# New slots for the dense jobs of a transformer block with differential attention, and a second residual buffer

## What was changed

The tables of slots are new: each dense job of many matmuls has an odd slot of its own, away from the value products and the output transposes; the fourth down product goes to slot 27 and both value projections to 29 and 31. The vector engine reads the results of the first transposes, of the output projection and of the down product one slot later than before, and `HELD` follows. The rotations, casts and norms get other slots, and GpSimd's second norm stands ahead of the rotations in a slot and the head normalisation behind them, now at the fourth slot of each eight and not the sixth. The second residual `x2` has two buffers, used in turn, each with its own semaphore for the store. The store and the writes of the rotated parts move in the list of the DMA queue. In the prologue two sums use the output bank in place of banks 2 and 3.

```diff
-X1T_LAG = 1
+X1T_LAG = 2
 AT_LAG = 2
-X1T_AT = (7, 8)
-QK_AT = (9, 11, 13, 15)
-AT_AT = (18, 19)
+X1T_AT = (6, 8)
+QK_AT = (11, 13, 15, 19)
+AT_AT = (17, 18)
 OP_AT = (21, 23)
-X2T_AT = (31, 33)
-A_AT = (35, 39, 43, 47, 53, 59)
-B_AT = (37, 41, 45, 51, 55, 61)
-DN_AT = (3, 4, 5, 6)
-V_AT = (29, 62)
-LN1_AT = (1, 3, 4)
-LN2_AT = (23, 27, 28)
-ROPE_AT = {13: (0, 6), 18: (6, 11), 20: (11, 14), 24: (14, 16)}
-CAST_AT = {18: (0, 1), 24: (2, 3)}
+X2T_AT = (30, 32)
+A_AT = (35, 39, 45, 49, 53, 59)
+B_AT = (37, 43, 47, 51, 55, 61)
+DN_AT = (3, 5, 7, 27)
+V_AT = (29, 31)
+LN1_AT = (0, 2, 3)
+LN2_AT = (24, 27, 27)
+ROPE_AT = {14: (0, 6), 20: (6, 11), 27: (11, 14), 33: (14, 16)}
+CAST_AT = {21: (0, 1), 33: (2, 3)}
...
-HELD = {"S": 1.0, "ST": 0.9, "OT": 1.5, "MT": 1.4, "X1T": 1.6, "QK": 1.4, "V": 1.4, "AT": 2.5, "OP": 1.5, "X2T": 2.5, "A": 2.5,
-        "B": 1.5, "DN": 1.5}
+HELD = {"S": 1.0, "ST": 0.9, "OT": 1.5, "MT": 1.4, "X1T": 2.5, "QK": 1.4, "V": 1.4, "AT": 2.5, "OP": 2.5, "X2T": 2.5, "A": 2.5,
+        "B": 1.5, "DN": 2.5}
...
-        x2 = sb("x2", [P, NT, E], F32)
+        x2 = sb("x2", [P, 2, NT, E], F32)
...
-                    if down and k == 1:
+                    if down and k == 4:
                         sp.wait_ge(down_used, NT * (i - 1))
-                        sp.dma_start(out_v[i - 2], x2[:, :, :]).then_inc(out_stored, 16)
+                        sp.dma_start(out_v[i - 2], x2[:, i % 2, :, :]).then_inc(out_stored[i % 2], 16)
...
-                        if k == 2:
+                        if k == 3:
                             write_parts(0, i + 1)
-                        if k == 3:
+                        if k == 4:
                             write_parts(1, i + 1)
-                        if k == 4:
                             for q in range(4):
                                 load_stack(i + 1, q)
...
-                            if t == OP_AT[h] + 1:
+                            if t == OP_AT[h] + 2:
                                 residual(i - 1, h)
-                            if t == OP_AT[h] + 2:
+                            if t == OP_AT[h] + 3:
                                 dve.wait_ge(post_used, NPOST * (i - 1) + POST_USED["OP", h] + 1)
-                                ln_stats(1, x2, i - 1, [2 * h, 2 * h + 1])
+                                ln_stats(1, x2[:, (i - 1) % 2], i - 1, [2 * h, 2 * h + 1])
...
-                        for cat, name, n in jobs_at(t - 1, i):
+                        for cat, name, n in jobs_at(t - 2, i):
                             if name == "DN":
                                 finish(i - 2, n)
...
-                    if t % 8 == 5 and (att if k >= 2 else post):
-                        out_normalise(*job_batch("att", "OT", k, i))
                     if pre and t == LN1_AT[2]:
                         layer_norm(0, x_pre, x1n, i + 1)
+                    if post and t == LN2_AT[2]:
+                        layer_norm(1, x2[:, (i - 1) % 2], x2n, i - 1)
                     if pre and t in ROPE_AT:
                         rope_ops(i + 1, *ROPE_AT[t])
-                    if post and t == LN2_AT[2]:
-                        layer_norm(1, x2, x2n, i - 1)
+                    if t % 8 == 3 and (att if k >= 2 else post):
+                        out_normalise(*job_batch("att", "OT", k, i))
```

More of the change, by code:

```diff
@@ L71, in _place @@
     JOBS.setdefault(t, []).append(job)
-X1T_LAG = 1
+X1T_LAG = 2
 AT_LAG = 2
-X1T_AT = (7, 8)
-QK_AT = (9, 11, 13, 15)
-AT_AT = (18, 19)
+X1T_AT = (6, 8)
+QK_AT = (11, 13, 15, 19)
+AT_AT = (17, 18)
 OP_AT = (21, 23)
-X2T_AT = (31, 33)
-A_AT = (35, 39, 43, 47, 53, 59)
-B_AT = (37, 41, 45, 51, 55, 61)
-DN_AT = (3, 4, 5, 6)
-V_AT = (29, 62)
-LN1_AT = (1, 3, 4)
-LN2_AT = (23, 27, 28)
-ROPE_AT = {13: (0, 6), 18: (6, 11), 20: (11, 14), 24: (14, 16)}
-CAST_AT = {18: (0, 1), 24: (2, 3)}
+X2T_AT = (30, 32)
[7 more added lines that the diff above has]
+CAST_AT = {21: (0, 1), 33: (2, 3)}
+for _k in range(QUADS):
+    _place(8 * _k + 1, "att", "OT", _k)
+    _place(8 * _k + 2, "att", "MT", _k)
 for _c in range(EC):
@@ L94 @@
     _place(V_AT[_h], "pre", "V", _h)
-for _k in range(QUADS):
-    _place(8 * _k + 1, "att", "OT", _k)
-    _place(8 * _k + 2, "att", "MT", _k)
 for _n in range(2):
@@ L109 @@
 LAST_JOBS = {}
-for _t, _jobs in JOBS.items():
+for _t, _jobs in sorted(JOBS.items()):
     for _cat, _name, _n in _jobs:
@@ L121 @@
 ORDER = [job for t in sorted(JOBS) for job in JOBS[t]]
-HELD = {"S": 1.0, "ST": 0.9, "OT": 1.5, "MT": 1.4, "X1T": 1.6, "QK": 1.4, "V": 1.4, "AT": 2.5, "OP": 1.5, "X2T": 2.5, "A": 2.5,
-        "B": 1.5, "DN": 1.5}
-POOL_OF = {}
-SHARED = (0, 1, 2, 3, 4, 5, 6)
+HELD = {"S": 1.0, "ST": 0.9, "OT": 1.5, "MT": 1.4, "X1T": 2.5, "QK": 1.4, "V": 1.4, "AT": 2.5, "OP": 2.5, "X2T": 2.5, "A": 2.5,
+        "B": 1.5, "DN": 2.5}
 def _banks():
@@ L137, in _banks @@
             for name, n in items:
-                x = min(POOL_OF.get(name, SHARED), key=lambda x: free[x])
+                x = min(range(7), key=lambda x: free[x])
                 bank[name, n] = x
@@ L275, in build @@
         shift_loaded = [sem(f"shift_loaded{n}") for n in range(2)]
-        out_stored = sem("out_stored")
+        out_stored = [sem(f"out_stored{n}") for n in range(2)]
         consts = sem("consts")
@@ L486, in _ @@
             iteration(B + 1, False, False, False, True)
-            sp.wait_ge(out_stored, 16 * B)
+            for n in range(2):
+                sp.wait_ge(out_stored[n], 16 * (B // 2))
         @block.tensor
@@ L627, in _ @@
             for c in range(EC):
-                mm = pe.matmul(banks[2][:, :], ones[:, :], raw[:, c, :], start=(c == 0), stop=(c == EC - 1))
+                mm = pe.matmul(o_bank[:, :], ones[:, :], raw[:, c, :], start=(c == 0), stop=(c == EC - 1))
             mm.then_inc(qk_sum_ready, 1)
@@ L634, in _ @@
             pe.wait_ge(abs_done, 6)
-            pe.matmul(banks[3][:, 0:5], ones[:, :], abs_sums[:, 0:5], start=True, stop=True).then_inc(scale_ready, 1)
+            pe.matmul(o_bank[:, 0:5], ones[:, :], abs_sums[:, 0:5], start=True, stop=True).then_inc(scale_ready, 1)
             pe.wait_ge(vo_split, 2)
@@ L847, in residual @@
                     dve.wait_ge(ld_xres, 16 * b + 16)
-                    wait(dve, out_stored, 16 * b)
-                dve.scalar_tensor_tensor(out=x2[:, 2 * h:2 * h + 2, :],
+                    wait(dve, out_stored[b % 2], 16 * (b // 2))
+                dve.scalar_tensor_tensor(out=x2[:, b % 2, 2 * h:2 * h + 2, :],
                                          in0=banks[BANK["OP", h]][:, :].rearrange("p (n e) -> p n e", n=2),
@@ L875, in finish @@
                 dve.wait_ge(down_ready, NT * b + n + 1)
-                dve.scalar_tensor_tensor(out=x2[:, n, :], in0=banks[BANK["DN", n]][:, 0:E], scalar=out_scale[:, 0:1],
-                                         in1=x2[:, n, :], op0=ALU.mult, op1=ALU.add).then_inc(down_used, 1)
+                dve.scalar_tensor_tensor(out=x2[:, b % 2, n, :], in0=banks[BANK["DN", n]][:, 0:E], scalar=out_scale[:, 0:1],
+                                         in1=x2[:, b % 2, n, :], op0=ALU.mult, op1=ALU.add).then_inc(down_used, 1)
             def iteration(i, att, pre, post, down):
@@ L963, in _ @@
             dve.wait_ge(qk_sum_ready, 1)
-            dve.tensor_reduce(qk_l1[:, :], banks[2][:, :].rearrange("p (s n) -> p s n", s=2), AX.X, ALU.max).then_inc(qk_unit, 1)
+            dve.tensor_reduce(qk_l1[:, :], o_bank[:, :].rearrange("p (s n) -> p s n", s=2), AX.X, ALU.max).then_inc(qk_unit, 1)
             dve.wait_ge(qk_unit, 1)
@@ L996, in _ @@
             cos, sin = cos_sin[:, 0, :], cos_sin[:, 1, :]
-            for side, room in enumerate((x2, x_res)):
+            for side, room in enumerate((x2[:, 0], x_res)):
                 even, odd, rot = raw[:, 2 * side, :], raw[:, 2 * side + 1, :], roped_even[:, side, :]
@@ L1015, in _ @@
             dve.wait_ge(scale_ready, 1)
-            dve.tensor_scalar(unscale[:, 0:2], banks[3][:, 3:5], 1.0 / HALF_SUM, FLOOR, ALU.mult, ALU.max).then_inc(vo_unit, 1)
+            dve.tensor_scalar(unscale[:, 0:2], o_bank[:, 3:5], 1.0 / HALF_SUM, FLOOR, ALU.mult, ALU.max).then_inc(vo_unit, 1)
             dve.wait_ge(vo_unit, 1)
@@ L1026, in _ @@
             dve.tensor_tensor(neg_lam[:, :], neg_lam[:, :], lam_e[:, 0:1], ALU.subtract).then_inc(lam_done, 1)
-            dve.tensor_scalar(scales[:, :], banks[3][:, 0:3], 1.0 / (HIDDEN * E), None, ALU.mult).then_inc(setup, 1)
+            dve.tensor_scalar(scales[:, :], o_bank[:, 0:3], 1.0 / (HIDDEN * E), None, ALU.mult).then_inc(setup, 1)
             dve.wait_ge(setup, 1)
```

## The program it belongs to

```python
n = layernorm(x)
q, k, v = n @ Wq.T, n @ Wk.T, n @ Wv.T        # 2*16 query/key heads of 8, 16 value heads of 16
q, k = rope(q), rope(k)
o1 = softmax(q1 @ k1.T * scale) @ v           # every head has two score maps
o2 = softmax(q2 @ k2.T * scale) @ v
attn = rmsnorm_per_head(o1 - lam * o2) * gamma * (1 - LAMBDA_INIT)
x = x + attn @ Wo.T
n = layernorm(x)
x = x + (silu(n @ w1q.T) * (n @ w3q.T)) @ w2q.T   # w1q, w3q, w2q: weights rounded to three values
```

## Where the time went without the edit

| what | before |
|---|---|
| time, median of 3 (lowest to highest) | 1026.04 us (1023.96 to 1026.95) |
| profiled execution: own time, span | 1024.97 us, 1023.1 us |
| granted TensorE clock, mean | 0.942 |
| TensorE matmul busy | 865.9 us (85%) |
| VectorE busy | 871.8 us (85%) |
| ScalarE busy | 731.9 us (72%) |
| GpSimd busy | 605.3 us (59%) |
| row maxima, L793, 1024 of them | 647.1 us, 682 ns each |
| exponentials, L663, 1024 of them | 559.4 us, 600 ns each |
| first query/key product of two batches in a row | at 421.8 and 537.3 us |

### Profiler output for the unedited kernel

One profiled execution on the slowest core, in us unless ns is written; L12 is line 12 of the kernel. 1 busy time (PEld: TensorE's weight loads), 2 busy tenths in 40 slices (PEclk: granted clock), 3 DMA queues, 4 the chain that ended last, 5 costly groups with the idle time before them and its releaser, 6 DMA issues. The chain is left out here.

```text
span 1023.1 us, 18254 instructions
## 1 busy us (share of the span) xinstructions
PE 865.9 (85%) x6150; PEld 323.5 (32%) x6150; DVE 871.8 (85%) x1658; ACT 731.9 (72%) x1379; POOL 605.3 (59%) x1110
## 2 busy tenths in 40 slices
PE   4249888988998898988998899988998899989947
PEld 2102222233243333332343333433242323333234
DVE  4998799989987999889987999889987999999224
ACT  2117788878867888778877788778877888778703
POOL 1103854786548854686557855686557855456642
PEclk9657899999999999999999999999998999999978
DMA  6310112011020112002020012002020111000000
GB/s 188 112 53 2 55 62 74 2 57 59 12 83 33 36 49 74 22 33 74 22 84 33 32 52 74 23 32 74 22 80 18 51 53 50 25 3 2 21 21 21
DMA packets 41918, 47.93 MB, mean 47 GB/s; under 512 B 3894, under 2 KB 34402, under 8 KB 41826
## 3 DMA queue, kind: packets, MB, share of 16 engines
q1 hardware_dynamic: 41826, 46.76, 14.2%
HBM read 29.45 MB, written 17.30 MB: 46 GB/s over the span
## 5 line engine op out<-in xcount | busy, mean ns | idle before, releaser
L793 DVE TENSOR_REDUCE row_max<-bank 128x1 f32<-128x512 f32 x1024 | 647.1, 682 | 41.9 <-PE bank L523 39.9
L663 ACT ACTIVATE probs<-bank 128x512 f32<-128x512 f32 x1024 | 559.4, 600 | 119.0 <-PE bank L513 112.4
L513 PE MATMUL bank<-q_stack,k_stack 32*128 32x512 f16 x1024 | 252.6, 394 | 37.8 <-DVE row_max L793 29.5
L534 PE MATMUL o_bank<-probs,v_sb 128*17 128x512 f32 x2048 | 277.6, 615 | 0.9 <-ACT o_sb L686 0.9
L523 PE MATMUL bank<-k_stack,q_stack 32*128 32x512 f16 x1024 | 216.7, 400 | 17.6 <-DVE row_max L793 13.6
L523 PEld LDWEIGHTS bank<-k_stack,q_stack 32*128 32x128 f16 x1024 | 51.3, 91 | 256.8 <-ACT probs L663 108.8
L592 PE MATMUL bank<-x2T,t 128*114 128x512 f16 x384 | 102.1, 394 | 11.7 <-DVE x2T L856 7.6
L1140 POOL TENSOR_TENSOR o_rms<-o_ms,minus_half 128x8 f32<-128x8 f32 x64 | 106.5, 1663 | 5.0
L1121 POOL TENSOR_SCALAR o_mul<-o_scaled,neg_lam 128x128 f32<-128x128 f32 x64 | 39.1, 612 | 96.0 <-DVE o_scaled L819 95.9
L1155 POOL TENSOR_TENSOR gT<-x1n,gT 114x512 f16<-114x512 f32 x48 | 55.6, 1158 | 66.8 <-ACT gT L726 66.4
L513 PEld LDWEIGHTS bank<-q_stack,k_stack 32*128 32x128 f16 x1024 | 63.3, 91 | 99.8 <-DVE row_max L793 55.7
(11 more groups left out here) (119 smaller groups left out, 1002.7 us busy)
## 6 DMA issues: line engine op xcount, KB each, us to landing
q_stack<-stack_q SPq DMA_DIRECT2D x64, 128.0 KB, 2.2
k_stack<-stack_k SPq DMA_DIRECT2D x64, 128.0 KB, 2.3
x_pre<-in_x SPq DMA_DIRECT2D x8, 512.0 KB, 4.1
stack_q<-parts SPq DMA_DIRECT2D x8, 512.0 KB, 2.7
stack_k<-parts SPq DMA_DIRECT2D x8, 512.0 KB, 3.2
q_stack<-max_rows SPq DMA_DIRECT2D x256, 2.0 KB
x_res<-in_x SPq DMA_DIRECT2D x8, 512.0 KB, 3.9
out<-x SPq DMA_DIRECT2D x8, 512.0 KB, 2.9
```

Of the source, the lines that this page charges most:

```text
L513: pe.matmul(bank[:, :], k_stack[rows, q, chunk * P:chunk * P + P], q_stack[rows, q, :], start=True, stop=True).then_inc(st_ready, 1)
L534: mm = pe.matmul(o_bank[32 * slot:32 * slot + VD + 1, :], v_sb[:, b % 2, c, head, :], probs[:, q % 2, c, slot, :], start=(c == 0), stop=(c ...
L663: act.activation(probs[:, q % 2, chunk, 2 * pair + j, :], banks[BANK["ST", 16 * q + n]][:, :], ACT.Exp, scale=exp_unit).then_inc(exp_done, 1)
L793: dve.tensor_reduce(row_max[:, q % 2, m // 2, max_slot(m, j):max_slot(m, j) + 1], banks[BANK["S", 16 * q + 2 * m + j]][:, :], AX.X, ALU.ma ...
```

## A guess before measuring

TensorE and the vector engine bound the steady part, waiting for each other through seven banks. Gains of 6.3 and 5.8 us a batch, taken as 5 us over seven batches (35 us), gave 991 us, between 966 and 1014.

## Timing with the edit

Run time went down by 3.7%.

The changed kernel takes 989.99 us (985.51 to 991.23, four runs) against 1026.09 us of the kernel before in the same comparison: ratio 0.9634, 95% interval 0.9596 to 0.9672. The profiled execution took 990.89 us, its span is 989.0 us.

A forecast was written before the change was run, and what follows sets the result against it.

The forecast's parts named there:

- The stall by a late cast: ScalarE in slot 18 waits for GpSimd's sixth rotation, delaying the second attention transpose; moving the cast returns TensorE 2.6 us a batch.
- The norm: Transposes of the second norm wait for GpSimd; putting that norm ahead of rotations returns TensorE 1.7 us a batch.
- The clock: The idle stretch leaves TensorE a lower clock at the first output projection; estimated gain 2 us a batch.
- The wait for the down products: Vector engine waits for four down products in adjoining slots; spread and read later, 2.0 us a batch can go.
- The sum: Gains a batch: TensorE 6.3 us, vector engine 5.8 us; 5 us taken for each of seven batches, 35 us.
- the attention's low part: Vector engine's wait for the low part in attention, counted as able to go, 1.8 us a batch.
- the wait behind scores: Vector engine's wait behind scores, 4.8 us, of which perhaps 2 us a batch can go.
- the cautious 5 us: Gain taken for each of seven batches, against 6.3 us counted for TensorE and 5.8 us for the vector engine.
- The way to the other side: Results held another slot leave too few banks, doubling the scores' 3.8 us wait a batch; near 1040 us; slower 0.10.

## Review

### Why the time fell to what was predicted, and which steps did not hold

The main cause of the measured 36 us (1026.09 to 989.99 us, ratio 0.9634 with an interval of 0.9596 to 0.9672) is that ScalarE no longer stops at the cast of a rotation that GpSimd has not finished and GpSimd's second norm no longer comes late, together with new slots for the transposes and the query/key and value products that go with the new lists. With that part, the second residual buffer and the later store, but the down and gate products crowded as before, the kernel took 997.49 us (0.9692 of the kernel before, 0.9642 to 0.9741).

- *The stall by a late cast.* The prediction read a 2.6 us wait of TensorE per batch as ScalarE held at a cast whose rotation GpSimd has not finished, with the copy of the row maxima, which frees a bank, behind it. That holds: ScalarE waited 2.42 us at the cast, the copy began 2.9 us after its rows were ready, and in the kernel after the wait is gone. The Trainium skill, page "TensorE: Matmul & The Clock Gate", section "Architectural detail: the array is 16× 32×32, not 1× 128×128", says that ScalarE and the vector engine work off their queues strictly first in, first out. The trace agrees: the copy was made after the casts, though its data had been there for 2.9 us.
- *The norm.* The 1.7 us wait a batch for GpSimd's second norm is gone too. That it stands ahead of the rotations in its slot explains a small part at most: with that order alone put back the wait was 0.7 us a batch and the kernel took 997.51 us (0.9685, 0.9648 to 0.9722). By the intervals this is not told apart from the whole change; if the order is worth anything, it is some 0.5 of the 3.7 per cent.
- *The clock: a term that was far too large.* TensorE's granted clock has two levels in the traces, 1.00 and 0.50. The prediction estimated a gain of 2 us a batch from the first output projection, which took 2.60 us behind the stall, while the second took 1.48 us. That projection now takes 1.49 us, but the lower level only moved to other work. In three steady batches of the kernel before, the granted clock fell to 0.50 four times, after each of the three waits for the copy and one of the three for the norm, 13.7 us in all. In the changed kernel it fell three times, after waits of 0.93 to 1.33 us for the row maxima, 10.2 us in all. Half the difference of 3.4 us, since 0.50 is half of 1.00, is an estimate of the gain: 1.7 us in three batches, 0.6 a batch. TensorE's busy time fell by 4.8 us there, but its matmuls, added up by line with no regard to overlap, took 408.4 us before and 406.9 after, so most of that fall is overlap and not clock. Over the whole program the clock did not rise: its mean was 0.942 in the profile before and 0.933 in that after (0.932 to 0.940 over four runs).
- *The wait for the down products: the step that failed.* The prediction counted 2.0 us a batch that the vector engine waits for four adjoining down products among what can go, and so as part of the gain. With the even spread of down and gate products, the later readers and the second residual buffer alone, that wait went, and the kernel took 1024.79 us (0.9981, 0.9957 to 1.0005): no gain shown. The vector engine waited for scores instead, 18.8 us in three batches in place of 13.7. And where the wait stayed (6.3 us in three batches) most of the gain was there without its going. By itself the 2.0 us was slack of an engine whose next input came no earlier.
- *The sum.* The prediction added up 6.3 us a batch for TensorE and 5.8 us for the vector engine, and took 5 us for each of seven batches. Five steady stretches of a batch each gave 5.0 to 6.9 us, 31.9 us in all; the first two stretches lost and the end, which holds one more batch, gained, 2.2 us net in the spans. TensorE got back the 4.3 us a batch of the two stalls as counted (13.0 us in three batches). It also got back 1.8 us a batch that the sum did not have, its waits for the low parts of the transposed inputs (3.0 and 2.5 us in three batches). On the vector engine the wait of 1.8 us for the attention's low part went as counted, and the wait behind scores fell by 0.9 us a batch (13.7 to 10.9 us in three) where 2 us were counted. That the total came out within about 1 us is partly luck: the clock and the down products gave less than was counted, and the low parts and the cautious 5 us made up for it.
- *The parts do not add.* New lists for GpSimd and ScalarE alone gave 1011.25 us (0.9855, 0.9834 to 0.9876), all the rest of the change with the old lists 1025.21 us (0.9978, 0.9949 to 1.0007). The sum of the two is 1.7%, the whole change is 3.7%. The prediction said nothing of this. The traces show why the slots are worth nothing by themselves, since the stalls are still there (2.2 us a batch on the copy of the shift rows, up to 2.2 us on the norm), and that without the new slots 13.0 us of removed stalls shortened three batches by 6.8 us. With the new lists alone 2.2 of the 5.5 us of waits for the low parts stayed, the query/key products and output projections waited 4.5 us for exponentials, which they do not in the whole change, and the granted clock was at 0.50 for 17.1 us of the three batches, 13.7 before. Which of the new slots turns the rest into time was not tried singly, nor was the new place of the head normalisation on GpSimd, which moved with the lists.
- *The way to the other side.* Results held longer were to leave too few banks. There is such a wait, scores behind the residual's read, but of 0.6 us a batch; waits of scores on the row maxima were 11.3 us in three batches and are 11.9.

What stays open is whether the even spread adds anything once the order is right: 0.9692 without it and 0.9634 with it have overlapping intervals, and three batches took 331.3 and 326.9 us in one profile each. The spread is also not complete, since one gate product, in slot 49, still shares its slot with output transposes. A kernel with the single residual buffer was not tried: the fourth down product in slot 27 needs the second one, but with the down products back in slots 3 to 6 it could have been. All that is shown of it is that the kernels with two buffers and without the new lists gained nothing (0.9981 and 0.9978).

### What to carry to other kernels

When an engine waits for a bank, look at what the engine that frees it was doing just before: a job further up its list that waits for a third engine can be the cause, as here, and the wait is named after the innocent copy. Move the jobs that a slow engine feeds as a group: with one cast moved alone the stall passed to the next cast, grew from 2.6 to 4.8 us and made the kernel 4% slower (1070.02 us, ratio 1.0415, 1.0364 to 1.0465). Do not count the waits of an engine as a gain before it is clear that its next input would come earlier. And do not count a higher clock as a gain while shorter stops remain: here the time at the lower level only fell from 13.7 to 10.2 us in three batches.

### What the runs showed of the hardware

A short stop of TensorE can be followed by a stretch at the lower of its two clock levels, but need not be. After 2.62 us of waiting the granted clock of the kernel before was still 1.00 from 556.5 to 558 us and 0.50 from 560 to 562 us; all three waits of that length were followed by such a stretch, and one of the three of 1.7 us. In the changed kernel it was 0.50 from 503 to 505 us, after 1.33 us of waiting, and eight value products took 1.91 us where they else take 1.05. A wait of 0.93 us, until 601 us, was followed by one too, while the next of 1.33 us, until 612 us, was not: the eight value products behind it took 1.05 us. The timeline of TensorE in the kernel after:

```profile
502.02 0.39 PE L521 MATMUL bank<-k_stack,q_stack 32*128 32x512 f16 x1 [1.33 <-DVE row_max L791]
502.12 0.47 PE L511 MATMUL bank<-q_stack,k_stack 32*128 32x512 f16 x2
502.52 1.91 PE L532 MATMUL o_bank<-probs,v_sb 128*17 128x512 f32 x8
...
506.20 1.05 PE L532 MATMUL o_bank<-probs,v_sb 128*17 128x512 f32 x8
```

The wait of 1.33 us comes at the turn of the batches, where the vector engine has score maxima and the gated layer's last products in one row, and it is the longest that the changed kernel still has in its steady part.
